# The output bias added to the x tiles by GpSimd, and ten more weight chunks cast to bf16 in DRAM during the output projection

**Profiler page.** One profiled execution on the slowest core, in us unless ns is written; L12 is line 12 of the kernel. 1 busy time (PEld: TensorE's weight loads), 2 busy tenths in 40 slices (PEclk: granted clock), 3 DMA queues, 4 the chain that ended last, 5 costly groups with the idle time before them and its releaser, 6 DMA issues.

```text
span 1609.8 us, 30131 instructions; the slowest of 8 cores (1589.4 to 1609.8 us)
## 1 busy us (share of the span) xinstructions
PE 1395.3 (87%) x9725; PEld 811.5 (50%) x9725; DVE 515.5 (32%) x1051; ACT 602.0 (37%) x848; POOL 232.8 (14%) x346
## 2 busy tenths in 40 slices
PE   1888876998899988999799899999999999977782
PEld 1444222455556655444334597777777764433331
DVE  5673599711111111455220132111111110131224
ACT  4554765087889985223200142111111112211120
POOL 2000000000000000000040100000000004464563
PEclk9999899999999999999899999999999999999896
DMA  9978999489999999545869899899999999999987
GB/s 231 221 168 98 115 108 111 59 92 116 109 106 184 163 128 110 165 157 153 166 153 208 172 165 202 168 185 197 183 196 187 238 303 306 287 292 301 273 259 234
DMA packets 61114, 292.40 MB, mean 182 GB/s; under 512 B 12080, under 2 KB 16176, under 8 KB 41520
## 3 DMA queue, kind: packets, MB, share of 16 engines
q0 software_dynamic: 39088, 182.39, 69.0%
q1 hardware_dynamic: 18576, 96.48, 18.7%
q10 hardware_dynamic: 3312, 11.61, 2.0%
HBM read 376.82 MB, written 97.55 MB: 295 GB/s over the span
## 4 chain that ended last, share of the span: by engine, by line
PE 66%; DMA 14%; issue 7%; DVE 6%; ACT 3%; POOL 2%; DVEq 0%; another core or an unknown queue 0%; ACTq 0%; SPq 0%; POOLq 0%
PE PS L1287 22%; PE PS L1121 8%; PE PS L1237 7%; PE PS L1141 7%; PE PS L1171 7%; DMA eo<-eo_st,eid 4%; PE PS L1034 4%; PE PS L1083 4%; DMA ring<-w_bf 3%; DMA g<-eo 2%; DMA out<-bt 2%; DMA ring<-wgu 2%; DMA x_in<-x_full 1%; ACT A_T L674 1%; PE PS L1298 1%
## 5 line engine op out<-in xcount | busy, mean ns | idle before, releaser
L1287 PE MATMUL PS<-ring,hTs 128*128 x2944 | 368.1, 271 | 7.2 <-DMA ring<-wgu 2.1
L1287 PEld LDWEIGHTS PS<-ring,hTs 128*128 128x128 bf16 x2944 | 281.7, 96 | 84.0 <-issue 22.3
L674 ACT ACTIVATE A_T<-PS,ebias 128x1024 bf16<-128x1024 f32 x256 | 263.9, 1113 | 79.7 <-PE PS L1121 78.6
L1141 PE MATMUL PS<-V,A_T 128*128 128x129 bf16 x2048 | 165.6, 224 | 20.5 <-issue 20.1
L1141 PEld LDWEIGHTS PS<-V,A_T 128*128 128x128 bf16 x2048 | 139.3, 100 | 85.4 <-issue 35.3
L1287 PE MATMUL PS<-ring,a_sp 128*128 x644 | 157.2, 385 | 17.7 <-DMA ring<-w_bf 16.8
L731 ACT ACTIVATE sg<-PS 128x128 f32<-128x128 f32 x184 | 51.1, 278 | 314.7 <-PE PS L1287 314.6
L1121 PE MATMUL PS<-q,K 128*128 128x512 bf16 x512 | 157.0, 388 | 10.2 <-issue 5.3
L991 DVE TENSOR_TENSOR at<-sg,PS 128x128 bf16<-128x128 f32 x184 | 53.0, 288 | 320.6 <-ACT sg L731 319.0
L745 ACT ACTIVATE eo_st<-PS 128x512 f32<-128x512 f32 x92 | 54.7, 597 | 203.9 <-DMA eo<-eo_st,eid 144.2
L1237 PE MATMUL PS<-hT,ring 128*128 128x512 bf16 x512 | 117.6, 392 | 4.5 <-issue 3.7
(11 more groups left out here) (197 smaller groups left out, 1293.8 us busy)
## 6 DMA issues: line engine op xcount, KB each, us to landing
ring<-wgu POOLq DMA_DIRECT2D x52, 1024.0 KB, 19.2
ring<-w_bf SPq DMA_DIRECT2D x44, 1024.0 KB, 20.0
w_bf<-wdn POOLq DMA_DIRECT2D x32, 1024.0 KB, 28.5
x_in<-x_full SPq DMA_DIRECT2D x16, 1024.0 KB, 10.6
g<-eo POOLq DMA_DIRECT2D x64, 256.0 KB
w_bf<-wgu POOLq DMA_DIRECT2D x12, 1024.0 KB, 28.1
x_t<-x_full SPq DMA_DIRECT2D x8, 1024.0 KB, 6.0
WoT<-woT POOLq DMA_DIRECT2D x1, 8192.0 KB, 62.4
```

The source lines that it names most:

```text
L674: e.activation(self.A_T[:, third], self.PS[:, half], AF.Exp, bias=self.ebias[:, 0:1], scale=SCL).then_inc(self.exp_out, 1)
L1141: ins = e.matmul(self.PS[:, o0:o0 + 129], self.A_T[:, a0:a0 + P], V[:, v0:v0 + 129], start=False, stop=(kc == 15 and qc % 2 == 1))
L1287: ins = e.matmul(out, stat, self.ring_bytes[:, bass.ds(at + first, 2 * width)].bitcast(BF16), **flags)
```

**Timings so far.**

| | before |
|---|---|
| time, median of 3 | 1603.41 us |
| the profiled execution, time | 1611.45 us |
| its span, slowest of 8 cores | 1609.8 us |
| TensorE busy | 1395.3 us (87%) |
| VectorE, ScalarE, GpSimd busy | 515.5, 602.0, 232.8 us |
| projection products, first and last start | 633.1 and 771.5 us |
| casts into w_bf, first and last start | 127.8 and 619.1 us |
| shared gate and up products, first and last start | 784.1 and 906.5 us |
| expert gate and up products | 916.2 to 1318.0 us |
| down products begin | 1320.5 us |

**Task.**

```python
x = x + _L0_attn_ref(_layernorm(x), ...)   # ends in: out @ Wo.T + bo
x = x + _L0_ffn_ref(_layernorm(x), ...)
...
h = _rmsnorm(x, rms_weight)
probs = softmax(ht @ router_w); topv, topi = top_k(probs, 2)
g = jnp.einsum('td,edf->tef', ht, w_gate)
u = jnp.einsum('td,edf->tef', ht, w_up)
eo = jnp.einsum('tef,efd->ted', jax.nn.silu(g) * u, w_down)
moe = jnp.einsum('te,ted->td', w_dense, eo)
sh = jax.nn.silu(ht @ sw_gate) * (ht @ sw_up) @ sw_down
```

**Modification.** The bias row is loaded once, spread over all partitions in f32 (bo_bc), and GpSimd adds it to each x tile when the tile is in; VectorE waits for that add instead of the load. The one-row products are gone. Six more gate and up chunks (positions 13, 21, 29, 37, 45, 53) and the four shared down chunks join W_BF, which grows from 44 to 54. The ten additional casts are issued by GpSimd during the projection, between its adds and the loads of the shared chunks. The shared down chunks are now read by SyncE's queue in the order of positions.

```diff
 W_BF = [p for p in range(NPOS)
-        if unit_at(p)[0] == "dn" or (p < 64 and (p % NE == 7 and p > 7 or p in (19, 27, 35, 43, 51)))]
+        if unit_at(p)[0] == "dn" or (p < 64 and (p % NE == 7 and p > 7 or p in (19, 27, 35, 43, 51) or (p % NE == 5 and 8 < p < 56)) or (unit_at(p)[0] == "sh"))]
...
+        def biased(tc):
+            if tc == 0:
+                e.wait_ge(self.w_in["rmsw"], 32)
+            e.wait_ge(self.tile_in[XB[tc]], 16 * XB[:tc + 1].count(XB[tc]))
+            x1 = self.x_t[XB[tc]]
+            e.tensor_add(x1[:, :], x1[:, :], self.bo_bc[:, :]).then_inc(self.xb_ready, 1)
...
-        e.dma_start(out=self.bo_row[0:1, :], in_=d["bo"][:, :]).then_inc(self.w_in["wo"], 16)
...
-        for i in range(34, len(W_BF)):
+        for i in range(34, 44):
             to_bf16(i)
+            if i in (36, 39, 42):
+                biased(i // 3 - 12)
...
         e.wait_ge(self.ao_out, 32)
+        between = {1: ("b3", 44, 45, "b4", 46, 47, "b5"), 2: (48, "b6", 49, 50, "b7"), 3: (51,), 4: (52, 53)}
         for f in range(8):
+            for what in between.get(f, ()):
+                if what in ("b3", "b4", "b5", "b6", "b7"):
+                    biased(int(what[1]))
+                else:
+                    to_bf16(what)
             if f == 1:
                 e.wait_ge(self.tile_out[3], 16)
                 e.wait_ge(self.stt_done, 4)
...
-        def shared_down(q):
-            pos = 64 + 9 * q + 8
-            self.slot_free(e, pos)
-            chunk(pos % RING, d["sdn"][q])
...
+        e.dma_start(out=self.bo_bc[:, :], in_=d["bo"][0:1, :].to_broadcast([P, H])).then_inc(self.w_in["rmsw"], 16)
...
-            e.wait_ge(self.tile_in[XB[tc]], 16 * XB[:tc + 1].count(XB[tc]))
+            e.wait_ge(self.xb_ready, tc + 1)
...
-            e.matmul(self.bank(nsl), self.ones_bf[0:1, :], self.bo_row[0:1, nsl * 512:(nsl + 1) * 512],
-                     start=False, stop=True).then_inc(self.o_done, 1)
```

More of the change, by code:

```diff
@@ L227, in tensors @@
         self.hT = sb("hT", 16 * NTOK, BF16, R0 + 8 * 8192)
-        self.bo_row = sb("bo_row", H, BF16, 203264, 1)
+        self.bo_bc = sb("bo_bc", H, F32, 208192)
         self.oh = [sb(f"oh{i}", 8 * NE, F32, 203264 + i * 256) for i in range(2)]
@@ L294, in semaphores @@
         self.o_done, self.x1_out, self.st2_ready = sem("o_done"), sem("x1_out"), sem("st2_ready")
-        self.stt_done, self.h_ready = sem("stt_done"), sem("h_ready")
+        self.stt_done, self.h_ready, self.xb_ready = sem("stt_done"), sem("h_ready"), sem("xb_ready")
         self.ht_tr, self.ht_out = sem("ht_tr"), sem("ht_out")
@@ L392, in to_bf16 @@
             kind, a, x = unit_at(W_BF[i])
-            e.dma_start(out=d["w_bf"][i], in_=d["wgu"][a, x] if kind == "gu" else d["wdn"][a, x]).then_inc(self.pre_sem[i % 3], 16)
+            src = d["wgu"][a, x] if kind == "gu" else d["wdn"][a, x] if kind == "dn" else d["sdn"][a]
+            e.dma_start(out=d["w_bf"][i], in_=src).then_inc(self.pre_sem[i % 3], 16)
+        def biased(tc):
[4 more added lines that the diff above has]
+            e.tensor_add(x1[:, :], x1[:, :], self.bo_bc[:, :]).then_inc(self.xb_ready, 1)
         e.wait_ge(self.xln_ready, 14)
@@ L491, in pair_in @@
                             in_=d[f"eo{q}"][j * NTOK + tc * P:j * NTOK + (tc + 1) * P, :]).then_inc(self.g_sem[n % 4], 16)
-        shared_down(0)
         e.wait_ge(self.hid_ready, 2)
@@ L497, in gpsimd_program @@
             eo_store(h)
-            if s == 21 and q < 3:
-                shared_down(q + 1)
             if q >= 1 and 6 <= s < 14:
@@ L887, in vector_program @@
             if tc == 0:
-                e.wait_ge(self.w_in["rmsw"], 16)
+                e.wait_ge(self.w_in["rmsw"], 32)
             else:
@@ L1170, in project @@
             for k in range(16):
-                e.matmul(self.bank(nsl), self.aoT[tc % 2][:, k * P:(k + 1) * P],
-                         self.WoT[:, k * H + nsl * 512:k * H + (nsl + 1) * 512], start=(k == 0), stop=False)
-            e.matmul(self.bank(nsl), self.ones_bf[0:1, :], self.bo_row[0:1, nsl * 512:(nsl + 1) * 512],
-                     start=False, stop=True).then_inc(self.o_done, 1)
+                ins = e.matmul(self.bank(nsl), self.aoT[tc % 2][:, k * P:(k + 1) * P],
+                               self.WoT[:, k * H + nsl * 512:k * H + (nsl + 1) * 512], start=(k == 0), stop=(k == 15))
+            ins.then_inc(self.o_done, 1)
         def h_turn(tc, half):
@@ L1199, in tensor_program @@
         ao_turn(0)
-        e.wait_ge(self.w_in["wo"], 32)
+        e.wait_ge(self.w_in["wo"], 16)
         for tc in range(8):
```

**Outcome.** Change in run time: +1.5%.

The changed kernel takes 1626.74 us (median of 4 runs, 1625.95 to 1631.8) against 1602.68 us for the kernel before: a ratio of 1.0147, 95% interval 1.0117 to 1.0176. It is slower by about 24 us. Medians here are over all runs and ratios over the undisturbed ones, so the two can differ a little.

What follows compares the result with a forecast made beforehand. The prediction took the output projection to be bound by TensorE. Its terms, -9.9 us for the bias, +2 for the spill and -6 for plain loads, sum to -14 us: 1589 us, range 1576 to 1607 us.

Steps and rivals of the forecast that it cites:

- the price of the spill: Shared gate and up products: some 25 us of cast work spilling from the projection would cost only 2 us.
- the ring holds chunks ahead there: Shared gate and up products: chunks already held in the ring were the reason to price the spill at 2 us.
- The cast's own cost: Output projection: three casts in flight land in 28.5 us, so one takes some 9.5 us of DMA engines, ten 95.
- the free time: Output projection: half of its 140 us, about 70 us, free on the DMA engines; 14 us to spare in 800 to 900.
- The bias: Output projection: 32 one-row products of 0.31 us removed, 9.9 us off TensorE's path; GpSimd's replacing adds hidden.
- The return from plain loads: Ten ring loads become plain copies: 5 us back in the expert down products, 1 us in gate and up passes.
- The other side: Tile 4 to tile 7: store plus reload 57 us against some 51; TensorE stands 22 us, 1615 us; chance of slower 0.14.

**Why the prediction was wrong.**

1589 us was forecast, in a range of 1576 to 1607 us, and the change made the kernel slower, 1626.74 us against 1602.68 us.

**The main cause.** The ten casts bring about 93 us of DMA work (length times the busy share of the DMA engines) into a stretch that had about 61 us of free DMA time, and so from the start of the output projection to the first expert product the kernel is bound by DMA and no longer by TensorE. On the median core, with the bias moved and no cast added, that stretch lasts 264.6 us at a DMA share of 0.77, 204 us of work. With the ten casts it lasts 309.7 us at 0.96, 297 us of work: 45 us more. With four casts in place of ten it lasts 264.4 us at 0.92, and the kernel runs at 0.985 of the time before in place of 1.015. Taking one wait out gave nothing back. With the routing's constants no longer held up by the store of h_d (the normalised rows, which the gathers read), the 24 us wait in the shared products vanished. The first expert chunk was then issued 21 us sooner, but TensorE waited 24.7 us for an expert chunk, and the stretch stayed at 314 us. The gathers still had to wait for that store, so this run alone would not decide; together with the run of four casts it leaves the amount as the cause. One thing stays open: all ten casts in another order were not tried.

**The step that failed** is the price of the spill. The prediction let 25 of the casts' 95 us run over from the projection into the shared gate and up products and priced them at 2 us, because "the ring holds chunks ahead there"; the stretch became 45 us longer than without the casts. The cast's own cost was right: 9.5 us each were forecast and (297 - 204) / 10 = 9.3 measured. Two errors followed. First, the free time was read from a window and not from the whole stretch. The projection was taken as half free, from a window with a share of 0.51; over its whole length the share was 0.59, and with the shared products, at 0.90, the stretch of 275.9 us had 74 us free. Taking 11 us out of TensorE's path took about as much off that, which left 61. So 93 - 61 = 32 us were missing at the very least. The DMA engines reached a share of 0.96 and not 1, and (204 + 95) / 0.96 = 311.5 us is close to the measured 309.7. Second, the chunks that the ring held ahead were not what ran late. The shared products waited for no chunk on any core. Late were the last store of h_d, which took 49.33 us on the slowest core where it had taken 23.8, the rows gathered from h_d, and the first expert chunks, and no buffer held those ahead.

**The bias.** 9.9 us were forecast for taking the one-row products off TensorE; moved alone, the bias gave a ratio of 0.9907 (0.9864 to 0.995), and the stretch shrank by 11.3 us. GpSimd's adds of 4.52 us were hidden, as forecast. Beside the ten casts the same move gave nothing: 309.7 us with it and 307.8 us with the casts alone. What is taken off TensorE's path is gained only while TensorE is the bound.

**The return from plain loads.** The ten chunks are cast ahead and later read as plain copies. 5 us were forecast for the down products and 1 us for the gate and up passes. From the first down product to the end the kernel gained 15.4 us (284.4 to 269.0), TensorE's wait for w_bf chunks falling from 16.8 to 5.0 us. The direction was right and the term was mis-sized by a factor of three. How much of it comes from the cheaper transfer, and how much from the shared down chunks being issued by SyncE and no longer in GpSimd's order, was not separated. The gate and up passes gained nothing: 403.1 us with the bias alone, 407.9 us with the change. The run with four casts kept the whole gain in the down products (269.1 us), so it comes from the shared down chunks. The six other casts were paid for and returned nothing that shows: they lowered the DMA share of the gate and up passes from 0.96 to 0.90, and those took 406.4 us without them and 407.9 us with them.

**The other side.** The prediction named a way in which the time could rise: the store of an x tile and the reload of its buffer come late, TensorE stands some 22 us, and the time is 1615 us. It is in the trace: tile 7's reload landed after 30.25 us, and TensorE stood 17.8 us where it had stood 6.35. But that was one face of the DMA bound and not its cause. With the ten casts and the one-row products left in, this wait stayed at 6.3 us, and the stretch was as long, 307.8 us.

**What to carry to other kernels.**

Before work is put into idle DMA time, multiply length and DMA share over the whole stretch up to the point where everything due has to have landed, add the new work, and compare the sum with the length that the compute engine will need after the change. If the sum is larger, the stretch becomes that long, and undoing the one wait that the profile names can just move it, as it did here. Ask of each piece of prepared work what it returns: here four of ten casts brought the whole return that could be measured, and the kernel with those four ran at 0.985 of the time before.

**What the runs showed of the hardware that was not expected.**

Transfers on one queue were slowed by casts on another. The stores and reloads of x tiles go through SyncE's queue and the casts through GpSimd's, at most three at a time. A store of 1 MB landed after a median of 4.1 us before, 16.6 us with four more casts and 20.9 us with ten, the longest of these after 41.9 us (each on the slowest core). The Trainium skill, "DMA: Bandwidth & Descriptors", section "Queues, rings and completion order", says that each DMA engine takes turns, packet by packet, between the queues that have work for it; the trace agrees in that the stores on the second queue were slowed about fivefold and not shut out.

GpSimd's add of 128 x 2048 f32 had a median of 4.52 us, at most 6.67 us on one core of the changed kernel. VectorE's scalar_tensor_tensor of the same size took 2.35 us as a rule, and in the kernel before on every core, but up to 6.22 us on a core of the changed kernel, and 3.43 us where it started at 741.16 us while GpSimd's add ran from 737.89 to 742.43. The Trainium skill, "GPSIMD Engine Reference", section "Performance versus the Vector engine", gives 4497 ns for such an add; the trace's 4.52 us agrees. Its section "Specifications" says that GpSimd shares its way to SBUF with VectorE and contends with instructions that read two inputs from there; the stretched instruction is of that kind. It cost nothing measurable in the kernel with the bias alone.

The granted clock fell with the waits: in 775 to 800 us, around the 17.8 us stand, it was 0.53 on the changed kernel's core 1, close to the level of 1.2 GHz, against 0.73 on core 3 before. Over the whole stretch it was 0.90 on the median core and 0.96 before. How much of the 45 us is the clock was not separated. It is argued, not shown, to be little: the DMA engines were at 0.96 over the stretch, and with the constants freed TensorE stood 26 to 38 us for its first expert chunks, so there a faster TensorE would only have waited longer.
